# Fourteen gathers ahead of the slots of a mixture of experts, nine between the scatters

## The diff under test

GpSimd issues 14 gathers instead of 23 ahead of the scatters, and one of the other nine behind each of the first nine scatters.

```diff
+IN_FRONT = 14
...
-                for j in range(SLOTS):
+                def gather(j):
                     nc.gpsimd.indirect_dma_start(out=rows[:, j, :], out_offset=None, in_=rows_dram[:, :],
                                                  in_offset=bass.IndirectOffsetOnAxis(ap=source[:, j:j + 1], axis=0)).then_inc(s_rows[j], 16)
+
+                for j in range(IN_FRONT):
+                    gather(j)
                 pool.wait_ge(s_target, 1)
                 for j in range(SLOTS):
                     pool.wait_ge(s_res, j + 1)
                     nc.gpsimd.indirect_dma_start(out=result_dram[:, :],
                                                  out_offset=bass.IndirectOffsetOnAxis(ap=target[:, j:j + 1], axis=0),
                                                  in_=results[:, j, :], in_offset=None).then_inc(s_stored, 16)
+                    if IN_FRONT + j < SLOTS:
+                        gather(IN_FRONT + j)
```

## The program it belongs to

```python
def _L1_ffn_ref(hidden_states, gate_w, sh_gate, sh_up, sh_down, rt_gate, rt_up, rt_down):
    ...
    logits = x @ gate_w
    top_val = jnp.max(logits, axis=-1, keepdims=True)
    top_id = jnp.argmax(logits, axis=-1)
    score = jax.nn.sigmoid(top_val)
    xs = x * score
    g = jnp.einsum('th,ehi->eti', xs, rt_gate)
    u = jnp.einsum('th,ehi->eti', xs, rt_up)
    act = jax.nn.silu(g) * u
    y = jnp.einsum('eti,eih->eth', act, rt_down)
    onehot = jax.nn.one_hot(top_id, E, dtype=x.dtype)
    routed = jnp.einsum('eth,te->th', y, onehot)
    shared = _swiglu(x, sh_gate, sh_up, sh_down)
    return (shared + routed).reshape(b, s, h)
...
x = x + 0.5 * _L1_ffn_ref(_layernorm(x, axis=-1), ...)
```

## Baseline

| | |
|---|---|
| time, median of 3 executions | 935.46 us (923.07 to 937.67) |
| the profiled execution: time, span | 938.87 us, 937.2 us |
| busy share of the span | TensorE 81%, VectorE 72%, ScalarE 41%, GpSimd 40% |
| gathers, L1545 (both mixtures) | 46, 951 ns each |
| scatters, L1550 (both mixtures) | 46, 970 ns each |
| TensorE's mean granted clock in the profiled execution | 0.925 |

### Profiler output for the unedited kernel

The page is one execution under the profiler, slowest core; times in us unless marked ns, Lnnn a source line. Parts: engine busy times, 40 slices in busy tenths (PEclk is TensorE's granted clock), DMA queues, the critical chain, the costliest instruction groups (busy, mean ns, idle before and its releaser), DMA issues. The chain is left out here.

```text
span 937.2 us, 16497 instructions
## 1 busy us (share of the span) xinstructions
PE 756.0 (81%) x6059; PEld 498.9 (53%) x6059; DVE 670.4 (72%) x1165; ACT 384.0 (41%) x686; POOL 374.7 (40%) x543
## 2 busy tenths in 40 slices
PE   0678987999989997678858965699999998895493
PEld 0356457788869985356535623344444443563362
DVE  7888867999877798988622356888999993442132
ACT  3123740112126502123613515177888888241151
POOL 3454016887871320454073540233333333007253
PEclk9999988999999998999988988599999999978697
DMA  3000000000000001300121126554000000011113
GB/s 83 0 1 1 1 0 1 2 1 1 1 1 2 1 1 50 102 1 1 45 50 26 40 78 206 93 100 72 10 9 10 9 9 11 4 45 48 18 40 115
DMA packets 33332, 30.28 MB, mean 32 GB/s; under 512 B 6534, under 2 KB 27590, under 8 KB 33254
## 3 DMA queue, kind: packets, MB, share of 16 engines
q1 hardware_dynamic: 29646, 22.37, 9.8%
q0 software_dynamic: 2944, 6.04, 2.5%
q10 hardware_dynamic: 664, 0.82, 0.4%
HBM read 17.28 MB, written 10.35 MB: 29 GB/s over the span
## 5 line engine op out<-in xcount | busy, mean ns | idle before, releaser
L2208 DVE TENSOR_REDUCE blockmax<-c_bank 128x8 f32<-128x1024 f32 x144 | 173.3, 1220 | 22.3 <-PE c_bank L2345 18.1
L2275 ACT ACTIVATE PT<-c_bank 128x1024 f32<-128x1024 f32 x144 | 146.8, 1026 | 37.0 <-PE c_bank L2367 34.7
L2381 PE MATMUL c_bank<-PT,V 128*9 128x256 f32 (+1 forms) x1408 | 87.0, 344 | 3.7 <-ACT OT L2267 2.6
L2338 PE MATMUL c_bank<-KA,QA 48*128 48x128 bf16 (+3 forms) x608 | 60.6, 284 | 23.8 <-DMA QA<-qk_parts_dram 11.7
L2158 POOL TENSOR_SCALAR_AFFINE_SELECT PT<-PT 128x256 f32<-128x256 f32 x128 | 49.1, 407 | 70.0 <-ACT PT L2275 70.0
L1006 PE MATMUL sums<-prod,ident 128*128 128x128 f32 x512 | 67.6, 289 | 9.4 <-DVE prod L1079 8.6
L1006 PEld LDWEIGHTS sums<-prod,ident 128*128 128x128 f32 x512 | 62.3, 199 | 16.8 <-DVE prod L1079 13.1
L1550 POOL DMA_INDIRECT routed_results<-results_m,target_m x46 | 44.6, 970 | 56.3 <-DVE results_m L1806 54.2
L399 PE MATMUL gu_f<-gu_wT,xqT_f 128*128 128x352 f32 x128 | 49.1, 532 | 12.7 <-DVE h_f L319 10.3
L2367 PE MATMUL c_bank<-QA,KA 51*128 51x128 bf16 (+3 forms) x480 | 57.1, 301 | 1.5 <-DMA QA<-nrows 0.7
L1829 DVE TENSOR_TENSOR r_h_m<-r_silu_m,m_bank_m 128x256 f32<-128x256 f32 x46 | 19.4, 421 | 50.7 <-ACT r_silu_m L1729 50.7
(11 more groups left out here) (379 smaller groups left out, 1787.1 us busy)
## 6 DMA issues: line engine op xcount, KB each, us to landing
scaled_rows<-xs_m SPq DMA_DIRECT2D x8, 256.0 KB, 2.3
back_m<-routed_results SPq DMA_DIRECT2D x8, 256.0 KB, 3.3
qk_parts_dram<-qk_parts SPq DMA_DIRECT2D x8, 256.0 KB, 2.5
qk_parts_dram<-qk_parts SPq DMA_DIRECT2D x4, 384.0 KB, 2.6
QA<-qk_parts_dram SPq DMA_DIRECT2D x6, 256.0 KB, 4.8
KA<-qk_parts_dram SPq DMA_DIRECT2D x6, 256.0 KB, 6.9
m_gu<-in_rt_gate SPq DMA_DIRECT2D x1, 1024.0 KB, 5.6
m_gu<-in_rt_up SPq DMA_DIRECT2D x1, 1024.0 KB, 8.2
```

The costliest lines, as they stand in the source:

```text
L2208: nc.vector.tensor_reduce(blockmax[:, h % 2, :, HALFQ * n:HALFQ * (n + 1)], slot_of((1, m)).rearrange("p b (n c) -> p b n c", c=P), AX.X, ...
L2275: nc.scalar.activation(PT[:, u % PRING, :, :], slot_of((0, u)), ACT.Exp, scale=SCALE).then_inc(s_pt, 1)
L2338: ins = nc.tensor.matmul(out[:, b, n * P:end * P], QA[at, h, PLACE[i] * P:(PLACE[i] + 1) * P], KA[at, h, spot * P:(spot + end - n) * P], s ...
L2381: ins = nc.tensor.matmul(O[32 * g:32 * g + DH + 1, f * P:f * P + n], V[:, b, j, h, :], PT[:, u % PRING, b, o:o + n], start=(a % len(VALUES ...
```

## Measured

Run time went up by 1.6%.

The change made the kernel slower by 1.6%: 948.39 us (median of 10, 938.73 to 954.93) against 938.23 us (median of 10, 923.07 to 941.78), ratio 1.016 with a 95% interval of 1.008 to 1.024. The profiled execution of after took 944.25 us, with a span of 942.5 us.

What follows compares the result with a forecast made beforehand. It took a silence ending behind the last gather, then slots of about 1.7 us with GpSimd's scatters following, as the bounds; 2 x (11.2 - 2.8) = 16.8 us off 935.5 gives about 918 us, range 903 to 932.

Steps and rivals of the forecast that it cites:

- nine gathers fewer in front bring 11.2 us per mixture: Front of each mixture: nine gathers leave, 9 x (0.94 + 0.30) us, so the slots start 11.2 us sooner.
- the silence of ScalarE and VectorE: Before the slots: waits of 22.04 and 22.52 us, ending 4.1 us behind the last gather, read as code or another transfer.
- the slots give back only 2.8 us: Slots of each mixture: GpSimd's scatters with nine late gathers take 40.1 us instead of 37.3, 2.8 us more.
- the late gathers come in time: Slots: each slot reads its rows twelve or more slots after the scatter that its late gather follows.
- The strongest way to the other side: Silence has its own length or moves into the slots; only GpSimd's 2 x 2.8 us remain, 941 us.

## Looking back

### Why the prediction was wrong

The main cause, shown: while GpSimd issues indirect transfers one right behind the other, every 1.2 to 1.3 us, the semaphore increments of TensorE reach the waiting engines late, and the change moved such transfers from in front of the slots into them. With the nine late gathers left out (the last nine slots then work on other slots' rows) the kernel took 909.11 us against 935.45; with all gathers in front and nine repeated between the scatters it took 962.31 us. So the shorter front alone gains 26 us, and the gathers between the scatters alone cost 27 us.

By the trace of the change itself, beside that of before, the two mixtures gained 22.2 us from the first gather to the first scatter, and lost 30.5 us from there to the end of the last scatter. The two halves alone would leave 0.5 us, where the medians are 10.2 us apart: in the first mixture the changed kernel's front was 2.9 us longer than with the late gathers left out (30.1 against 27.2 us), and its slots 2.8 us longer than with repeated ones (52.4 against 49.6 us). Why that is so stays open.

The measured ratio, 1.016, lies within 2%, to which the prediction gave its largest chance, 0.52. That was luck: the loss that outweighs the gain stood nowhere in its sum.

- That nine gathers fewer in front bring 11.2 us per mixture: right in the sum. From the first gather to the first scatter the trace shows 9.2 and 13.0 us less, 22.2 us for the 22.4 us forecast; that one mixture fell short by as much as the other went over is luck.
- That the silence of ScalarE and VectorE is code, or another transfer, that arrives when the gathers' traffic has drained: wrong in its mechanism. The silence of 22 us in the second mixture did end 4.1 us behind the last gather, but in the first mixture of before ScalarE worked in the midst of the gathers, which ran until 497.26 us. The prediction read only the last wait there, of 4.83 us, and passed over the longer one ahead of it:

```profile
490.69 0.60 ACT L1703 ACTIVATE sh_silu_m<-m_bank_m 128x512 f32<-128x512 f32 x1 [12.46 <-remote]
```

  After the change ScalarE's silence in the second mixture ended 1.2 us behind the last front gather, not 4.1. And in the silence of 22 us (855 to 877 us) the instruction queues moved a single block, which started at 857.1 us, ahead of nearly all of the silence, in these lines of the DMA view:

```profile
q0 software_dynamic: 509, 1.04, 26.9%
q8 instruction: 1, 0.02, 0.3%
```

  and the next block of the other instruction queue came at 878.09 us, when ScalarE was at work again since 877.05. The Trainium skill, page "Runtime: NRT & Kernel Launch", section "Instruction fetch mechanics", says that a sequencer fetches the next block while it executes the current one; of that these rows show only that no block's arrival ended the silence. What was late were TensorE's increments: that of the matmul that started at 857.52 was recorded at 877.03, and ScalarE started at 877.05.
- That the slots give back only 2.8 us, since nine pairs of 2.51 us and fourteen scatters of 1.27 us are 40.1 us: this is the step that failed. It was GpSimd's list alone, with the slots' 1.7 us taken as given. The stretch from the first scatter to the end of the last took 52.4 and 52.7 us, so 15.1 and 15.4 us were given back, as ScalarE waited for late increments of TensorE in the slots. GpSimd's list was not what counted: with nine memsets of 0.97 us behind the first nine scatters, a pair took 2.11 us, GpSimd was full and fell behind, and ScalarE still never waited for TensorE longer than 0.6 us; the slots were held up (42.1 us for the stretch) only when the scatters left over went out every 1.27 us.
- That the late gathers come in time: right. The kernel with all rows in place from the start and nine gathers repeated is held up in the same way (49.6 and 52.3 us).
- The strongest way to the other side had named a silence that moves into the slots, but priced it with 2.8 us per mixture, 941 us in all. A price could have been taken from the rows of before: beside 23 gathers in a train stood a silence of 22 us, and the change made a train of ten transfers and one of eight in the second mixture's slots. An engine that waits in the slots would have had to be priced by that silence.

What stays open is where inside the chip TensorE is held up. A matmul's end is modelled in the trace, so these rows do not tell an increment that is held from a matmul that itself ends late. The runs exclude other traffic (nine loads of 64 KB from SyncE at the same places, with 16 increments each as well: 931.62 us against 935.45), the rows of the late gathers (16 in place of 128: 962.39 us) and GpSimd's being busy (the memsets). They leave what GpSimd does to issue an indirect transfer, when it does so without a pause. Plain transfers from GpSimd were not tried, nor gathers with pauses between them, nor a steady pace between 1.3 and 1.6 us.

### What to carry to other kernels

Price a train of back-to-back transfers from GpSimd by what the other engines wait for meanwhile, not by GpSimd's own time, and keep it out of stretches in which engines hand each other work every few hundred nanoseconds. When a wait is put down to "remote" or to a DMA of an earlier stage, read in the code which semaphore it is and compare the producer's end with the consumer's start: here the gap (a matmul that ended at 858.1 us, a ScalarE that started at 877.05) was visible before the change. Where a gain in front and a loss behind nearly cancel, run each half alone.

### What the runs showed of the hardware that had not been expected

- While GpSimd issued indirect transfers every 1.2 to 1.3 us, TensorE's increments came late, by up to 20.6 us in front (a matmul that ended at 856.39 us, recorded at 876.97, before the change) and by up to 5 us in the second mixture's slots after it. With a transfer every 1.68 us (the scatters of before) or every 2.11 us (parted by memsets) ScalarE waited for TensorE 1.0 us at most. ScalarE's and VectorE's own recorded increments stayed on time.
- The lateness set in some microseconds into such a train: 3.4 us (catching-up scatters), 3.8 us (scatters and gathers in turn) and 7.3 us (gathers in front) after its first transfer. In the slots it grew along the train, from 0.5 to 4.8 us in the first one of the second mixture.
- A gather of 16 rows took GpSimd 0.87 us and one of 128 rows 0.97 us, at the same place.
- Nine loads of 64 KB from SyncE beside the scatters (56 GB/s in all) cost nothing that could be measured (ratio 0.999, 0.995 to 1.003).
- In the second mixture of after the granted clock was 1.00 while TensorE ran without a gap (878.5 to 882.5 us), 0.77 on the mean while it waited in between (882.5 to 905 us), and 1.00 again from 913 us on.
